# Cross-attention and quantised FFN on one core: the last projection in column halves, warming matmuls ahead of the gate and behind up, and the first high parts of down's input formed on VectorE

## The diff under test

- The projections of the last two steps are made in two column halves of 256, the first in bank YB, the second in bank LB (3). VectorE adds each half by itself, in one instruction that also takes its maximum (`last_half`), takes its statistics, and takes its minimum in a further pass (`last_lowest`); the second minimum stands behind the variance. The extremes of batch 7 become two columns of `stats`.
- `quantiser` reads the spread extremes of the gate's input in PSUM; the copy to `worst_all` is gone.
- `keep_warm(15)` behind the projection becomes 13, with 2 more behind the transposes of the extremes, and 14 ahead of the gate becomes 12.
- Behind up, `keep_warm(10)` that waited for the extremes of the product becomes `keep_warm(108)` directly behind the last evacuation of up and `keep_warm(29)` that waits for the second of the three minima.
- For the first three pieces of down's input VectorE forms the high part itself; ScalarE only rounds them.
- One earlier addition to `y` is scaled the other way, so that the last one needs one operation and a scale less.

```diff
@@ -46,6 +46,7 @@
 Q_AHEAD = 6
 STEPS = NG * QUADS
 LATE = STEPS - Q_AHEAD
+LOWER = -3.0e38
 CAP = QMAX + 0.5 - 2.0 ** -6
 SIG_TOP = 11.090339630053647
 LOWEST = ((0, 4), (4, 8), (8, FT))
@@ -159,6 +160,8 @@
         top_i = top[:, :].bitcast(I32)
         y_ext = small("y_ext", [P, B, 2])
         worst = small("worst", [P, 2])
+        last_ext = small("last_ext", [P, 2, 2])
+        last_bn = small("last_bn", [P, 2, 6])
         worst_all = small("worst_all", [P, 2])
 
 
@@ -167,7 +170,7 @@
 
         psum = stack.enter_context(nc.psum_tensor("bank", [P, 8, 512], F32))
         banks = [psum[:, i, :] for i in range(8)]
-        SC, OB, YB, QB, WB = 0, 4, 5, 6, 7
+        SC, LB, OB, YB, QB, WB = 0, 3, 4, 5, 6, 7
 
         def UP_BANK(n):
 
@@ -214,6 +217,7 @@
         top_round, top_arg, top_step, top_out = (sem(n) for n in ("top_round", "top_arg", "top_step", "top_out"))
         p_round, u_round, o_prod = sem("p_round"), sem("u_round"), sem("o_prod")
         oq_round, oq_hi, oq_lo = sem("oq_round"), sem("oq_hi"), sem("oq_lo")
+        oq_first = sem("oq_first")
         d_mm, y_ready = sem("d_mm"), sem("y_ready")
 
         wq_d = wq.rearrange("(c p) n -> p c n", p=P)
@@ -315,7 +319,7 @@
                     load_turned(wgu[:, FT + u], FT + u, wu_loaded)
             for j, s in enumerate(w_stored):
                 sp.wait_ge(s, 16 * ((UNITS + 1 - j) // 2))
-            sp.wait_ge(wo_mm, STEPS)
+            sp.wait_ge(wo_mm, STEPS + 1)
             for u in range(FT):
                 load_turned(wd_s[:, u], 2 * FT + u, wd_loaded)
             for b in range(B - 1):
@@ -441,6 +445,19 @@
                 if hq == 0 and t >= 2:
                     pe.wait_ge(y_add, t // 2)
                 pe.wait_ge(o_hi, t + 1)
+                if t >= STEPS - 2:
+                    for at, bank in ((0, YB), (256, LB)):
+                        for hh in range(4):
+                            for r in range(2):
+                                nc.tensor.matmul(banks[bank][:, at:at + 256], o_s[:, 0, hh * P:(hh + 1) * P],
+                                                 wo_s[:, par, r, hq * 4 + hh, at:at + 256], start=hq == 0 and hh == 0 and r == 0, stop=False)
+                        pe.wait_ge(o_lo, t + 1)
+                        for hh in range(4):
+                            mm = nc.tensor.matmul(banks[bank][:, at:at + 256], o_s[:, 1, hh * P:(hh + 1) * P],
+                                                  wo_s[:, par, 0, hq * 4 + hh, at:at + 256], start=False, stop=hq == 1 and hh == 3)
+                        if hq == 1 or at > 0:
+                            mm.then_inc(wo_mm, 1)
+                    return
                 for hh in range(4):
                     for r in range(2):
                         nc.tensor.matmul(banks[YB][:, :], o_s[:, 0, hh * P:(hh + 1) * P], wo_s[:, par, r, hq * 4 + hh, :],
@@ -496,16 +513,17 @@
                 for b in X2_AT.get(t, ()):
                     transpose_x2(b)
             project(STEPS - 1)
-            keep_warm(15)
+            keep_warm(13)
 
             pe.wait_ge(worst_out, 1)
             nc.tensor.transpose(banks[SC][0:1, 0:P], worst[:, 0:1], ident[:, :])
             nc.tensor.transpose(banks[SC][0:1, P:2 * P], worst[:, 1:2], ident[:, :]).then_inc(x_turned, 1)
+            keep_warm(2)
             pe.wait_ge(ones_set, 1)
             pe.wait_ge(x_top, 1)
             nc.tensor.matmul(banks[SC + 1][:, 0:2], ones[0:1, :], x_worst[0:1, 0:2], start=True, stop=True).then_inc(x_spread, 1)
             transpose_x2(B - 1)
-            keep_warm(14)
+            keep_warm(12)
 
 
             def ffn_part(m, th, t, c, bank):
@@ -566,8 +584,9 @@
                                               start=c == 0 and n == 0, stop=c == HC - 1 and n == 2)
                 mm.then_inc(u_mm, 1)
             pe.wait_ge(u_free, 2 * FT + 1)
-            pe.wait_ge(worst_out, 5)
-            keep_warm(10)
+            keep_warm(108)
+            pe.wait_ge(o_stat, len(LOWEST) - 1)
+            keep_warm(29)
 
             pe.wait_ge(wd_loaded, 16 * FT)
             for b in range(B):
@@ -763,9 +782,7 @@
             act.wait_ge(q_inv, 5)
             for i, (b, first, end) in enumerate(OQ_PIECES):
                 rounded(up_i[:, first:end, b * P:(b + 1) * P], up[:, first:end, b * P:(b + 1) * P], QO).then_inc(oq_round, 1)
-                if i < 3:
-                    oq_half(i)
-                elif i >= 4:
+                if i >= 4:
                     oq_half(i - 1)
             oq_half(len(OQ_PIECES) - 1)
 
@@ -887,8 +904,26 @@
 
                 b = t % QUADS // 2
                 dve.wait_ge(wo_mm, t + 1)
-                nc.vector.scalar_tensor_tensor(out=y[:, b, :], in0=banks[YB][:, :], scalar=WO_OUT, in1=y[:, b, :],
-                                               op0=ALU.mult, op1=ALU.add).then_inc(y_add, 1)
+                if t == STEPS - QUADS - 1:
+
+                    nc.vector.scalar_tensor_tensor(out=y[:, b, :], in0=y[:, b, :], scalar=1.0 / WO_OUT, in1=banks[YB][:, :],
+                                                   op0=ALU.mult, op1=ALU.add).then_inc(y_add, 1)
+                else:
+                    nc.vector.scalar_tensor_tensor(out=y[:, b, :], in0=banks[YB][:, :], scalar=WO_OUT, in1=y[:, b, :],
+                                                   op0=ALU.mult, op1=ALU.add).then_inc(y_add, 1)
+
+            def last_half(half):
+
+                b, cols = B - 1, slice(half * 256, half * 256 + 256)
+                dve.wait_ge(wo_mm, STEPS + half)
+                nc.vector.tensor_tensor_reduce(y[:, b, cols], banks[YB if half == 0 else LB][:, cols], y[:, b, cols], WO_OUT, LOWER,
+                                               ALU.add, ALU.max, last_ext[:, 0, half:half + 1]).then_inc(y_add, 1)
+                dve.wait_ge(y_add, NG * B + half)
+                nc.vector.bn_stats(last_bn[:, half, :], y[:, b, cols]).then_inc(ln2_stat, 1)
+
+            def last_lowest(half):
+                nc.vector.tensor_reduce(last_ext[:, 1, half:half + 1], y[:, B - 1, half * 256:half * 256 + 256], AX.X,
+                                        ALU.min).then_inc(y_ext_out, 1)
 
             for c in range(HC):
                 dve.wait_ge(wk_hi, c + 1)
@@ -984,9 +1019,18 @@
                 if t in EXT_AT:
                     ln2_extremes(EXT_AT[t])
             nc.vector.memset(ones, 1.0).then_inc(ones_set, 1)
-            add_y(STEPS - 1)
-            ln2_stats(B - 1)
-            ln2_extremes(B - 1)
+            last_half(0)
+            last_lowest(0)
+            last_half(1)
+            dve.wait_ge(ln2_stat, B + 1)
+            nc.vector.bn_aggr(mv[:, B - 1, :], last_bn[:, :, :].rearrange("p s n -> p (s n)")).then_inc(ln2_mv, 1)
+            dve.wait_ge(ln2_mv, B)
+            nc.vector.tensor_scalar(veps[:, B - 1:B], mv[:, B - 1, 1:2], 1e-5, None, ALU.add).then_inc(ln2_var, 1)
+            last_lowest(1)
+            dve.wait_ge(ln2_rstd, B)
+            dve.wait_ge(y_ext_out, B + 1)
+            nc.vector.tensor_scalar(stats[:, QX, :, B - 1:B + 1], last_ext[:, :, :], mv[:, B - 1, 0:1], rstd[:, B - 1:B],
+                                    ALU.subtract, ALU.mult).then_inc(x2_stat, 1)
 
 
             def worst_of(q, n):
@@ -1004,6 +1048,8 @@
             def quantiser(q, floor, sign=1.0):
 
                 c, above, below = qc[:, q, :], worst_all[:, 0:1], worst_all[:, 1:2]
+                if q == QX:
+                    above, below = banks[SC + 1][:, 0:1], banks[SC + 1][:, 1:2]
                 chain(nc.vector.tensor_scalar(c[:, 2:3], above, below, floor, ALU.add, ALU.max))
                 chain(nc.vector.reciprocal(c[:, 4:5], c[:, 2:3]))
                 nc.vector.tensor_scalar(c[:, 6:7], c[:, 4:5], sign * QMAX, None, ALU.mult)
@@ -1023,13 +1069,12 @@
                 chain(nc.vector.tensor_scalar(qc[:, q, 1:2], qc[:, q, 0:1], QMAX * 1e-12, None, ALU.mult))
 
             dve.wait_ge(x2_stat, B)
-            worst_of(QX, B)
+            worst_of(QX, B + 1)
             ln2_apply(B - 1)
             dve.wait_ge(x_turned, 1)
             nc.vector.tensor_reduce(x_worst[0:1, 0:2], banks[SC][0:1, 0:2 * P].rearrange("p (n k) -> p n k", n=2),
                                     AX.X, ALU.max).then_inc(x_top, 1)
             dve.wait_ge(x_spread, 1)
-            chain(nc.vector.tensor_copy(worst_all[:, :], banks[SC + 1][:, 0:2]))
             quantiser(QX, QMAX * 1e-12)
             scale_of(QX, 1.0)
             chain(nc.vector.tensor_scalar(qc[:, QX, 9:10], qc[:, QX, 3:4], 2.0 / W_SCALE, None, ALU.mult))
@@ -1135,7 +1180,12 @@
                 if i < len(OQ_PIECES):
                     b, first, end = OQ_PIECES[i]
                     cols = slice(b * P, (b + 1) * P)
-                    dve.wait_ge(oq_hi, i + 1)
+                    if i < 3:
+                        dve.wait_ge(oq_round, i + 1)
+                        nc.vector.tensor_scalar(oq[:, 0, first:end, cols], up_i[:, first:end, cols], 0.5, None, ALU.mult).then_inc(oq_first, 1)
```

(3 more changed lines are left out.)

## The computation

```python
B, T, H = 8, 128, 512                                  # x: (8, 128, 512) f32; FFN width 1376
x = x + xattn(layernorm(x), ctx, Wq, Wk, Wv, Wo)       # 32 heads of 128, 4 kv heads, keys = [ctx, x]
x = x + ffn(layernorm(x))

def act_qdq(x, bits=16):                               # one scale for the WHOLE tensor
    qmax = 2 ** bits - 1
    mn, mx = min(x.min(), 0.0), max(x.max(), 0.0)
    scale = max((mx - mn) / qmax, 1e-12)
    zp = clip(round(-mn / scale), 0, qmax)
    q = clip(round(x / scale) + zp, 0, qmax)
    return (q - zp) * scale

def ffn(x):
    xq = act_qdq(x)
    up = act_qdq(xq @ wu.T)                            # wg, wu, wd: 4-bit, a scale for each 32 values
    gate = act_qdq(xq @ wg.T)
    sig = fixed_qdq(sigmoid(gate), 1.0 / 65536.0)
    gate = act_qdq(gate * sig)
    o = act_qdq(gate * up)
    return o @ wd.T
```

## Where the time went without the edit

| what | value |
|---|---|
| median of 3 runs | 815.98 us (815.93 to 817.34) |
| profiled execution: own time, span | 816.17 us, 814.4 us |
| PE busy | 774.8 us (95%) |
| DVE busy | 599.7 us (74%) |
| ACT, POOL busy | 434.0 us (53%), 242.9 us (30%) |
| chain that ended last | PE 79%, DVE 10%, DMA 4%, POOL 3%, ACT 2% |
| mean granted TensorE clock | 0.983 of full speed |

### One profiled run, no edit

How to read it: one execution, slowest core, us unless ns; L and a number is a source line. 1 busy time by engine, 2 the same in 40 slices (tenths; PEclk the granted TensorE clock), 3 DMA queues, 4 the chain that set the end, 5 groups by cost and what they waited for, 6 DMA issues and landing times.

```text
span 814.4 us, 12628 instructions
## 1 busy us (share of the span) xinstructions
PE 774.8 (95%) x4771; PEld 466.9 (57%) x4771; DVE 599.7 (74%) x1110; ACT 434.0 (53%) x941; POOL 242.9 (30%) x374
## 2 busy tenths in 40 slices
PE   9999999999999999999999999999999999941998
PEld 3446476666666666666666666665544444420445
DVE  5976467788777878767778777898777459989531
ACT  5545447555566655655655555555630019782920
POOL 0720323456334366343456434434300000000000
PEclk9999999999999999999999999999999999985999
DMA  9643145766546666555765547888772000000011
GB/s 319 138 137 117 39 90 133 169 130 156 104 105 159 154 140 145 102 130 122 177 139 137 127 98 136 157 180 150 140 119 46 1 0 1 1 0 0 27 39 39
DMA packets 212044, 87.59 MB, mean 108 GB/s; under 512 B 178832, under 2 KB 195472, under 8 KB 211984
## 3 DMA queue, kind: packets, MB, share of 16 engines
q1 hardware_dynamic: 211984, 86.79, 47.3%
HBM read 31.72 MB, written 10.75 MB: 52 GB/s over the span
## 4 chain that ended last, share of the span: by engine, by line
PE 79%; DVE 10%; DMA 4%; POOL 3%; ACT 2%; issue 1%; SPq 1%; ACTq 0%; DVEq 0%; POOLq 0%
PE bank L338 21%; PE bank L514 12%; PE bank L446 12%; PE bank L430 10%; PE bank L418 9%; PE bank L583 7%; PE bank L450 6%; DVE arena L777 3%; DVE stats L1127 1%; DVE arena L1117 1%; DMA arena<-arena 1%; POOL arena L1204 1%; ACT arena L591 1%; POOL arena L1160 1%; DMA arena<-in_ctx_t 1%
## 5 line engine op out<-in xcount | busy, mean ns | idle before, releaser
L338 PE MATMUL bank<-arena 128*128 128x256 f16 (+1 forms) x1872 | 260.1, 292 | 1.1 <-DVE arena L777 1.1
L338 PEld LDWEIGHTS bank<-arena 128*128 128x128 f16 x1872 | 182.9, 98 | 83.3 <-DVE arena L777 1.3
L1160 POOL TENSOR_SCALAR arena<-arena,rsum 128x256 f32<-128x256 f32 x256 | 133.8, 523 | 288.6 <-DVE rsum L836 274.4
L777 DVE SCALAR_TENSOR_TENSOR arena<-bank,arena 128x512 f16<-128x512 f32 x160 | 109.7, 689 | 113.1 <-ACT arena L591 112.9
L777 DVE SCALAR_TENSOR_TENSOR arena<-arena 128x512 f16<-128x512 f32 (+4 forms) x198 | 171.9, 882 | 19.8 <-ACT arena L591 18.9
L591 ACT ACTIVATE arena<-bank 128x512 f16<-128x512 f32 x160 | 94.7, 596 | 159.0 <-PE bank L430 98.9
L591 ACT ACTIVATE arena<-arena 128x512 f16<-128x512 f32 (+4 forms) x173 | 135.4, 807 | 48.8 <-POOL arena L1190 15.0
L634 ACT ACTIVATE arena<-bank,nmax 128x256 f32<-128x256 f32 x256 | 117.9, 472 | 47.6 <-DVE nmax L828 46.0
L446 PE MATMUL bank<-arena 128*128 128x512 f16 x512 | 121.0, 379 | 0.7 <-ACT arena L591 0.7
L514 PE MATMUL bank<-arena 128*128 128x512 f16 x507 | 109.8, 379 | 0.2 <-DVE stats L1058 0.2
L430 PE MATMUL bank<-arena 128*128 128x512 f16 x384 | 93.4, 379 | 2.5 <-DMA arena<-arena 2.5
(11 more groups left out here) (102 smaller groups left out, 503.8 us busy)
## 6 DMA issues: line engine op xcount, KB each, us to landing
arena<-in_w_units SPq DMA_DIRECT2D x33, 256.0 KB, 3.7
w_ready<-arena SPq DMA_DIRECT2D x33, 256.0 KB, 3.2
arena<-in_wq SPq DMA_DIRECT2D x32, 256.0 KB, 3.4
arena<-in_wo SPq DMA_DIRECT2D x32, 256.0 KB, 3.5
arena<-in_x SPq DMA_DIRECT2D x2, 1024.0 KB, 11.6
out<-arena SPq DMA_DIRECT2D x7, 256.0 KB, 2.0
arena<-arena SPq DMA_TRANSPOSE x72, 4.3
arena<-in_wk SPq DMA_DIRECT2D x4, 256.0 KB, 4.8
```

What stands on the lines that cost most here:

```text
L338: last = nc.tensor.matmul(bank, a(i, c), b(j, c), start=start and c == 0 and n == 0, stop=stop and c == chunks - 1 and n == 2)
L777: return nc.vector.scalar_tensor_tensor(out=dst, in0=src, scalar=scale, in1=part, op0=ALU.mult, op1=ALU.subtract)
L1160: done = nc.gpsimd.tensor_scalar(p_s[:, t % 2, :, hh, :], p_s[:, t % 2, :, hh, :], rsum[:, t % 2, hh:hh + 1], P_SCALE, ALU.mult, ALU.mult)
```

## On the chip

New time over old: 0.9977, so close to no change.

| | before | after |
|---|---|---|
| median of 20 runs | 816.76 us (815.59 to 817.56) | 814.76 us (814.28 to 815.73) |
| ratio | | 0.9977, 95% interval 0.9971 to 0.9983 |
| profiled execution: own time, span | 816.17 us, 814.4 us | 814.59 us, 812.8 us |
| PE busy | 774.8 us | 800.4 us |

0.9977 of 816.76 us is a gain of 1.9 us (1.4 to 2.4). The two profiled executions differ by 1.6 us. In one of the later series a single execution of the kernel before took 1045.96 us at a mean granted clock of 0.746; no comparison uses it.

The account below looks back on a forecast made before the run. The prediction took short chains on VectorE, ScalarE and GpSimd to hold TensorE up where the change acts. It summed 0.5 us ahead of the gate and 0.4 us behind up to 0.9 us, giving 815.1 us, range 814.1 to 815.8.

Parts of the forecast that it names:

- 0.5 us ahead of the gate: Ahead of the gate: VectorE's shorter chain, 0.4 us, and the dropped copy, 0.1 us, start the gate 0.5 us earlier.
- 0.4 us behind up: Behind up: the first low part starts at about 753.65 instead of 753.82, and down starts about 0.4 us earlier.
- Ahead of the gate VectorE's chain gets 0.4 us shorter: Ahead of the gate: extremes can be scaled at about 600.8 instead of 601.22, the second minimum hidden behind GpSimd's root.
- The copy that falls away: Gate's quantiser: copying two values costs less than 0.29 us, reading PSUM three times takes some back; 0.1 us, an estimate.
- VectorE forming the first high part: Behind up: first low part starts at about 753.65 instead of 753.82; warming had lasted until 754.55; down 0.4 us earlier.
- The clock gives nothing more: In down: TensorE's clock was already 1.00 from 754 on, though it had fallen in the idle stretch; no gain.
- The clock might fall in the break between the two bursts of warming: Strongest way to slower: about 4 us of down at half speed costs 2 us, giving 817.1; unlikely, slower 0.04.
- more would come if the clock rose later in ordinary executions: Down's clock: further gain if it rises later in ordinary executions of the kernel before than in the profile; no size.

## Review

### Why the direction was right and the size too small

The kernel became faster by 1.9 us (1.4 to 2.4), from 816.76 to 814.76 us; 0.9 us had been forecast, 0.5 us ahead of the gate and 0.4 us behind up. The main cause of what was missed is TensorE's clock in down. The two profiled executions, counted from marks close to the changes, show 0.74 us ahead of the gate and 0.22 us behind it, 1.0 us in all; the other 0.9 us stands in the times alone. The warming behind up, put alone into the kernel before, gave 0.8 us (0.1 to 1.6), though in the profile it makes the stretch from the gate to the end of down no shorter than in a kernel before whose clock rose early (145.84 against 145.85 us). And the kernel after without any warming there is 2.0 us slower than with 20 warming matmuls, its down 59.83 us instead of 57.24 us long.

That the time itself, 815.1 us, came out within 0.4 us of the 814.76 measured is luck. The forecast subtracted its 0.9 us from 815.98 us, the median of three executions; over twenty it is 816.76 us. A base 0.8 us too low hid most of a gain 1.0 us too small: from 816.76 us the same sum gives 815.9 us.

1. *Ahead of the gate VectorE's chain gets 0.4 us shorter, with the additions in column halves and the second minimum hidden behind GpSimd's root.* Right in size, 0.55 us, but the halves have no part in it. With the last projection, addition and statistics put back to full width the stretch to the gate is as short (74.93 against 74.94 us), so the column halves are not what gained. What is left is the maximum that comes out of the addition itself (0.69 us with it and without) and the minimum beside the root.

2. *The copy that falls away is worth 0.1 us net.* 0.19 us: with the copy back the stretch is 75.13 us. Reading the two values in PSUM costs nearly nothing (0.22 us instead of 0.21 us for the first of the instructions). Together the part ahead of the gate brought 0.74 us in the profiles, and 0.9 us (0.2 to 1.6) in the times when it was made alone.

3. *VectorE forming the first high part makes the low part ready 0.15 us earlier, and down starts 0.4 us earlier since the warming matmuls no longer hold it up.* Half of that showed in the profiles. The low part was 0.12 us earlier, and so was down's first matmul, counted from the all-reduce behind the gate (88.39 against 88.51 us); to the end of down the gain is 0.22 us. The forecast took the end that the profile gives for the last warming matmul, 754.55, for down's start, but down's first matmul is recorded at 754.39, 0.14 us behind its low part in the kernel before as in the kernel after. Only where the clock rose later did the warming matmuls hold down up: by 0.6 us more in the profile with a rise of 5.0 us. High parts on VectorE alone changed nothing in the times (ratio 0.9999, 0.9990 to 1.0008).

4. *The clock gives nothing more, for it was 1.00 from 754 us on in the kernel before.* This is the step that failed, and the term that was sized at zero. It was read from one profiled execution, in which the clock rose 3.0 us behind the first warming matmul. The rise is not tied to the kernel. In the profiles of the study it came 3.0, 3.2, 3.4, 4.2, 5.0, 5.3 and 5.7 us behind the first matmul of the burst. Ten warming matmuls lasted 4.42 us where the clock rose after 5.0 us, and down's first matmuls then ran at half clock too. With the high parts on ScalarE, the stretch from the gate's all-reduce to the end of down took 145.84 us with the clock held, 145.85 at a rise of 3.0 us and 146.71 at 5.0; with those of the first pieces on VectorE, 145.64 held and 145.94 at 3.4. The whole part behind up, made alone, gave 1.1 us (0.4 to 1.9) where the profile pair shows 0.21, and the standard deviation of the executions fell from 0.53 to 0.29 us. The mean granted clock of each execution says the same. Of 86 executions of the kernel before in three later series, 11 had 0.983, as the profiled one had, and 75 had 0.981, that is, a longer time at half clock; the 75 were slower in every series, by 0.74, 0.60 and 0.88 us in the mean. The forecast was read from the rarer, faster kind. The Trainium skill, "TensorE: Matmul & The Clock Gate", section Part 1, says that the chip looks at activity in windows that run freely and do not start with the kernel, and that the point of the rise therefore varies from run to run; the delays above agree that it varies, and they spread wider, from 3.0 to 5.7 us, than the half microsecond to either side of 4 us that it names.

5. *The clock might fall in the break between the two bursts of warming.* It did not: in a break of 1.7 us it stayed at 1.00. It fell in a break of 5.6 us between bursts of 108 and 10.

The forecast sentence that more would come if the clock rose later in ordinary executions named the right mechanism and gave it no size. What stays open is how the rise is spread over ordinary executions: seven profiled ones are too few for its mean, and the mean clock of an execution tells how long the clock was low, not when it rose (0.981 also stands in a profile whose rise came after 3.4 us). So the 0.8 us of the warming is measured, and that most of it is the clock is supported by the executions' mean clocks; how much exactly is not shown. With the changes ahead of the gate alone, the executions fell into groups as much as 1.7 us apart, of which a rise 2 us later explains 0.9 us. The 0.63 us by which the profiled execution after was ahead before any changed code had run belongs to no change; other profiles of the study scatter there as much.

### What to carry to other kernels

A clock window of one profile shows one draw: before a stage's start is called warm, ask how the time would look had the clock risen 2 us later, look at the mean granted clock of the other executions, and let the warming burst begin so early that it covers the late case (here 7 us were enough in one profile and too few in another; holding the clock all through cost nothing that the times show, where TensorE was idle anyway). A reduction that rides on an elementwise pass was free on VectorE here (0.69 us with and without), a pass split in two was not (0.36 and 0.41 us): look first for passes that can be merged or put beside another engine's wait, and count work on the busy engine before splitting columns to start sooner. An edit that makes an operand ready earlier is worth nothing while filler work on the consumer ends later; compare the operand's end with the recorded start of the consumer's first instruction. And a forecast of a time needs its base from as many executions as its check: the median of three was 0.8 us off here, nearly the size of the effect.

### What the runs showed of the hardware

- The granted clock rose 3.0 to 5.7 us behind the first matmul of a burst that followed 5.6 to 33 us without matmuls, in seven profiles; the code of that stage was the same in two of them (3.0 and 5.0 us). A cold start of down cost 2.6 us at a rise of 5.3 us.
- An elementwise VectorE instruction with an accumulating maximum took 1.08 ns a value from SBUF: 4096 f32 values in 4.41 us, as long as `tensor_reduce` takes over them. Without an accumulator, from int32 to f16, 256 values took 0.29 us and 512 took 0.42 us, 0.5 ns for each value more; a reduction of f32 values took 0.41 and 0.68 us, 1.05 ns for each value more. The Trainium skill, "VectorE: DVE Perf Modes", the perf-mode tier table, has `tensor_scalar` on f32 in SBUF at twice the rate of `tensor_reduce`. The 0.5 and 1.05 ns agree with that for the plain form on 4-byte input; from f32 to f32 only one size was seen (0.54 us for 512 values), and the accumulating form does not reach it.
- An addition from PSUM that also delivers its maximum took 0.69 us for 512 values, the plain addition 0.69 us; the read of the accumulator takes 0.08 us behind it, mostly overlapped.
- GpSimd's power on one value per partition takes 0.55 us: a pass of VectorE over 512 values (0.68 us, started 0.16 us ahead of it) was hidden behind it as well as one over 256.
